# Projections of token chunks 2 and 3 placed between the attention steps of the first stage, and the last values at the start of the second

## The chip, the cores and the metric

The kernel runs on the 8 cores of one Trainium2 chip, each core on one of the 8 batch elements and with no exchange between them. The metric is device time of the slowest core, in microseconds (us). Engines are named as in the profile: PE (TensorE, matmuls), PEld (its weight loads), DVE (VectorE), ACT (ScalarE), POOL (GpSimd), SP (SyncE, which issues DMAs). A time such as 168.8 is a place in the trace, counted from the first instruction.

## The reference

One transformer layer on x of 2048 tokens by 1024 channels for each core.

```python
x = x + attn(layernorm(x))
x = x + ffn(layernorm(x))
# attn, 16 heads, R1 = 4, R2 = 8, head size 64, causal:
A1 = einsum('bnhr,bmhr->bhnm', q1, k1)      # q1, k1 = x @ Wq1.T, x @ Wk1.T: 64 columns each
A2 = einsum('bnhr,bmhr->bhnm', q2, k2)      # q2, k2: 128 columns each
attn = softmax(mask(A1 * A2 * SCALE)); out = (attn @ v) @ Wo.T + bo
# ffn, weights are int32 times 1/127, hidden size 3072:
h = silu(x @ wg.T) * (x @ wu.T); out = h @ wd.T
```

A1 times A2 is one product over 32 pairs (r, s): the kernel expands q1 and q2 of each head to 32 rows each, multiplies them elementwise, and does the same for k.

## The kernel before

Tokens are columns. They are cut into 4 chunks c of 512 tokens, and the 16 heads into 8 pairs p.

**The prologue** (L663 to L680 on PE) makes queries, keys and most values of all four chunks before any attention. For each chunk:

- `stats1` takes mean and variance by 16 matmuls with a matrix of 1/1024 (on the bf16 copy `xb` and on the squares `xsq`), `variance` and `rstd_first` finish them, POOL subtracts the mean (`centre`), DVE multiplies by 1/sigma (`normalise`, 8 steps of 128 channels) into `xn`. All this is done one chunk ahead of its use.
- `project` makes q1 and k1 (one bank), q2 and k2: 3 groups of 8 matmuls into banks 4 to 6, which ACT copies out.
- `expand` has 16 steps, a Q and a K step for each pair p. A step is two matmuls of 512 columns with matrices of ones (E), ACT copies one result (`exsc`), DVE multiplies it by the other in PSUM into `Q33` or `K33`.
- `values` puts 4 matmuls of the value projection between two steps of `expand` (2 for chunk 2, none for chunk 3). ACT evicts them into `VO`.

In the pass of chunk 3, steps 0 to 7 also carry the first two groups of maxima. Row maxima are what softmax subtracts: `maxima` makes scores with query rows on the partitions, 128 queries at a time, and DVE reduces them (`reduce_round`, L963). A group G = 8c + p has 4 rounds in chunk 0, 8 in chunk 1 and so on, and is worked two groups ahead of its use.

**The attention stages.** Stage c has 8 pairs times NK[c] = 4(c+1) key tiles, so 32, 64, 96 and 128 slots. In a slot PE issues in this order: `scores` of the slot, the first round of maxima, `weigh` of the slot before (exp(S) times V), then some *fill* units (one unit is about one matmul of 512 columns), then further rounds. ACT does the slot's exp (L888) and, once for each pair, copies the weighed sums out of PSUM (`un`, L897). DVE does `reduce_round`. The results of `maxima` go through one buffer A_PS (banks 2 and 3): the next round waits until DVE has read the last. Scores go through one buffer S_PS (banks 0 and 1), weighed sums through PV (banks 4 and 5). Banks 6 and 7 belong to the fill, taken in turn. A fill group may start when the group two before it has been read (`f_free`).

**What is filled** stands in `base_section`, and `section` adds at their due places the groups `rb`, which spread 1/sum over a pair's rows (4 small matmuls and two DVE multiplies, L1030 and L1031). Section 0 is 12 groups of values left over (`V_LATER`: 4 of chunk 2, 8 of chunk 3), 8 matmuls each. Section 1 starts with 12 groups `rest` of 4 units with no work, then the output projection `wo` of chunk 0, its layernorm, and the feed-forward of chunk 0. `share` spreads the units of a section evenly over its slots, and `done_in` tells ACT and DVE in which slot they read a group. From section 1 on, section n is the feed-forward work of chunk n - 1. The last section, after attention, is the feed-forward of chunk 3.

SP issues the loads of x and, in the stages, for each pair the transposed maxima, the sums and the load of one residual tile. POOL issues the weight tiles into a ring of 10 buffers.

## Time and profile before

| | |
|---|---|
| median of 3 runs | 1248.26 us (1246.52 to 1249.26) |
| the profiled execution | 1247.05 us |
| its span on the slowest core (core 1) | 1245.5 us |
| spans of the 8 cores | 1229.9 to 1245.5 us |
| PE, DVE, ACT, POOL busy | 1098.8, 700.6, 494.9, 306.7 us |
| mean granted TensorE clock | 0.949 to 0.968 of 2.4 GHz |
| chain of waits by engine | PE 72%, DVE 12%, issue 7%, ACT 4%, DMA 4% |

The span is one execution on one core, from its first to its last instruction. "Granted clock" 1.00 is 2.4 GHz and 0.50 is 1.2 GHz. The chain of waits follows the work that ended last back to its beginning.

### The profile page before, as it was taken

The page shows a single profiled execution, that of the slowest core. Times are in us where ns is not written, and L with a number is a line of the kernel's source. Part 1 is how long each engine was busy: PE and PEld are TensorE (multiplying, and loading weights), DVE is VectorE, ACT ScalarE, POOL GpSimd, SP SyncE. Part 2 cuts the span into 40 slices and gives each one's busy share as a digit, 9 for nine tenths or more (in the row PEclk, how much of TensorE's full clock was granted, in tenths as well). Part 3 has the DMA queues.
Part 4 walks back from the last instruction along what each step waited for, and adds up shares of the span by engine and source line. Part 5 has one row for each costly group of instructions (what it writes and reads, how often), then busy time and mean ns, then how long its engine had stood idle before and what let it go on. Part 6 is the DMA issues. An engine that isn't in the chain of part 4 may idle for free.

```text
span 1245.5 us, 19864 instructions; the slowest of 8 cores (1229.9 to 1245.5 us)
## 1 busy us (share of the span) xinstructions
PE 1098.8 (88%) x6240; PEld 436.9 (35%) x6240; DVE 700.6 (56%) x917; ACT 494.9 (40%) x636; POOL 306.7 (25%) x471
## 2 busy tenths in 40 slices
PE   2888788798999888988999888987999999889998
PEld 0333234333333333333333333332333333334443
DVE  3455757677555655666666656766777621443321
ACT  3466455244333323534443433644455545211100
POOL 1434400014222222242232221213111111242221
PEclk8899879687999999998999999999999999989999
DMA  9420512052788787739677864504222253434444
GB/s 216 112 68 1 86 39 40 19 74 49 120 130 129 113 130 165 130 70 183 131 146 145 195 136 113 104 9 131 76 87 75 79 146 110 128 127 144 145 149 130
DMA packets 70915, 136.48 MB, mean 110 GB/s; under 512 B 23264, under 2 KB 23392, under 8 KB 70560
## 3 DMA queue, kind: packets, MB, share of 16 engines
q0 software_dynamic: 41232, 107.77, 41.2%
q1 hardware_dynamic: 29584, 27.45, 8.3%
q8 instruction: 56, 0.92, 0.3%
q14 instruction: 43, 0.35, 0.1%
HBM read 142.32 MB, written 29.36 MB: 138 GB/s over the span
## 4 chain that ended last, share of the span: by engine, by line
PE 72%; DVE 12%; issue 7%; ACT 4%; DMA 4%; POOL 1%; DVEq 0%; SPq 0%; ACTq 0%; POOLq 0%
PE ps L775 25%; PE ps L788 12%; PE ps L712 10%; PE ps L693 6%; PE ps L645 5%; DVE mpart L963 5%; PE ps L753 4%; PE ps L596 2%; PE ps L729 2%; PE ps L629 1%; DMA xf<-xT 1%; DVE xn L954 1%; PE ps L659 1%; DMA dcol<-un 1%; DVE h L1055 1%
## 5 line engine op out<-in xcount | busy, mean ns | idle before, releaser
L963 DVE TENSOR_REDUCE mpart<-ps 128x2 f32<-128x1024 f32 (+2 forms) x320 | 340.6, 1064 | 220.2 <-PE ps L645 140.3
L888 ACT ACTIVATE Pt<-ps 128x1024 bf16<-128x1024 f32 (+1 forms) x320 | 286.5, 895 | 401.9 <-PE ps L693 231.7
L775 PE MATMUL ps<-xn,ring 128*128 128x512 bf16 x1536 | 374.2, 383 | 30.4 <-DVE actg L1050 13.8
L775 PEld LDWEIGHTS ps<-xn,ring 128*128 128x128 bf16 x1536 | 146.6, 98 | 222.1 <-issue 66.5
L788 PE MATMUL ps<-h,ring 128*128 128x512 bf16 x768 | 185.9, 389 | 5.5 <-DVE h L1055 3.9
L562 POOL DMA_DIRECT2D ring<-wscr x187 | 100.4, 538 | 350.2 <-PE ps L775 222.7
L712 PE MATMUL ps<-Pt,VO 128*128 128x512 bf16 (+3 forms) x640 | 179.7, 364 | 0.0
L645 PE MATMUL ps<-K,Q 33*128 33x512 bf16 (+3 forms) x640 | 119.0, 365 | 45.2 <-DVE mpart L963 44.5
L693 PE MATMUL ps<-Q,K 33*128 33x512 bf16 (+3 forms) x640 | 118.3, 366 | 9.0 <-ACT Pt L888 6.7
L1050 DVE SCALAR_TENSOR_TENSOR actg<-th,ps 128x512 f32<-128x512 f32 x96 | 65.7, 685 | 86.1 <-ACT th L920 86.1
L788 PEld LDWEIGHTS ps<-h,ring 128*128 128x128 bf16 x768 | 75.2, 100 | 98.0 <-issue 17.6
L920 ACT ACTIVATE th<-ps 128x512 f32<-128x512 f32 x96 | 57.3, 597 | 125.2 <-PE ps L775 124.8
L1055 DVE SCALAR_TENSOR_TENSOR h<-actg,ps 128x512 bf16<-128x512 f32 x96 | 65.7, 684 | 26.5 <-PE ps L775 25.4
L693 PEld LDWEIGHTS ps<-Q,K 33*128 33x128 bf16 x640 | 31.6, 93 | 137.1 <-issue 137.1
L564 POOL DMA_DIRECT2D ring<-wgT x40 | 21.3, 533 | 187.6 <-PE ps L753 117.5
L712 PEld LDWEIGHTS ps<-Pt,VO 128*128 128x128 bf16 x640 | 39.8, 99 | 77.7 <-issue 66.3
L1059 DVE TENSOR_TENSOR resid<-resid,ps 128x512 f32<-128x512 f32 x32 | 21.9, 685 | 78.6 <-PE ps L788 78.4
L753 PE MATMUL ps<-attn,ring 128*128 128x512 bf16 x256 | 62.8, 390 | 0.6 <-DVE resid L1035 0.3
L531 POOL TENSOR_TENSOR cen<-resid,mean 128x512 f32<-128x512 f32 x32 | 42.2, 1332 | 76.4 <-DVE xn L1047 65.1
L645 PEld LDWEIGHTS ps<-K,Q 33*128 33x128 bf16 x640 | 34.1, 95 | 74.7 <-issue 74.5
L659 PE MATMUL ps<-maskrhs_sb,masklhs_sb 64*128 64x64 bf16 x1024 | 59.9, 196 | 0.0
L659 PEld LDWEIGHTS ps<-maskrhs_sb,masklhs_sb 64*128 64x128 bf16 x1024 | 49.1, 100 | 19.1 <-issue 3.5
(76 smaller groups left out, 845.9 us busy)
## 6 DMA issues: line engine op xcount, KB each, us to landing
ring<-wscr POOLq DMA_DIRECT2D x187, 256.0 KB, 3.5
wscr<-ring POOLq DMA_DIRECT2D x80, 256.0 KB, 6.1
ring<-wgT POOLq DMA_DIRECT2D x40, 256.0 KB, 5.6
ring<-wuT POOLq DMA_DIRECT2D x40, 256.0 KB, 5.6
ring<-wdT POOLq DMA_DIRECT2D x40, 256.0 KB, 5.4
xf<-xT SPq DMA_DIRECT2D x8, 1024.0 KB, 10.3
resid<-xT SPq DMA_DIRECT2D x32, 256.0 KB, 7.7
out<-resid SPq DMA_DIRECT2D x32, 256.0 KB, 4.3
```

Source lines behind the costliest of these rows:

```text
L562: e.dma_start(out=ring[slot], in_=wscr[k // 2][:, k % 2, :]).then_inc(ld_ring[slot], 16)
L645: mm = e.matmul(to[:, hh * 512:hh * 512 + wd], Q33[c][p][p0:p0 + 33, qt * 128:(qt + 1) * 128], K33[p][p0:p0 + 33, rd * 512:rd * 512 + wd], ...
L659: mm = e.matmul(to[:, c0:c0 + 64], masklhs_sb[r, m0:m0 + 128], maskrhs_sb[r, kind * 64:kind * 64 + 64], start=False, stop=(half == 1))
L693: mm = e.matmul(S_PS[:, hh * 512 + off:(hh + 1) * 512], K33[p][p0:p0 + 33, i * 128:(i + 1) * 128], Q33[c][p][p0:p0 + 33, off:512], start=T ...
L712: mm = e.matmul(PV[:, hh * 512 + off:(hh + 1) * 512], VO[:, v0:v0 + 128], Pt[n % 2][:, hh * 512 + off:(hh + 1) * 512], start=(i == 0), sto ...
L753: mm = e.matmul(fb, ring[t % RING][:, k * 128:(k + 1) * 128], attn[k], start=(k == 0), stop=(k == 7))
L775: mm = e.matmul(fb, ring[t % RING][:, k * 128:(k + 1) * 128], xn2[k], start=(k == 0), stop=(k == 7))
L788: mm = e.matmul(fb, ring[t % RING][:, k * 128:(k + 1) * 128], h[8 * j + k], start=(j == 0 and k == 0), stop=(j == 2 and k == 7))
L888: e.activation(Pt[n % 2].rearrange("p (a t) -> p a t", a=2)[:, :, off:512], S_PS.rearrange("p (a t) -> p a t", a=2)[:, :, off:512], AF.Exp ...
L963: e.reduce_max(mpart[G % 2].rearrange("p (a x) -> p a x", a=2)[:, :, qt * 4 + rd:qt * 4 + rd + 1], frm.rearrange("p (a t) -> p a t", a=2)[ ...
L1050: e.scalar_tensor_tensor(act_g[m % 2], th[m % 2], 1.0, fb, ALU.add, ALU.mult).then_inc(f_sem(key), 1)
L1055: e.scalar_tensor_tensor(h[m], act_g[m % 2], 63.5, fb, ALU.mult, ALU.mult).then_inc(f_sem(key), 1)
```

## The change

Only chunks 0 and 1 (`NFIRST` = 2) are now projected, expanded and given values in the prologue. After the pass of chunk 1 the prologue has `stats1(3)` and `project(2)`, and stage 0 begins. The first two groups of maxima move from the pass of chunk 3 to steps 4 to 11 of the pass of chunk 1. Stage 0 gets a fill that is written slot by slot (`slots_of_section0`):

- `ex`: `expand` for chunks 2 and 3, in halves of 256 tokens: 32 halves for each chunk, two or three in a slot. The two products of a half share one bank. ACT copies columns 0 to 255 and DVE multiplies by columns 256 to 511. In its slot DVE reads a half one unit late, so the last half of a slot is read by DVE in the next slot, after that slot's maximum.
- `val`: the 8 value groups of chunk 2, whole, in 8 of the slots, between the first and second half of the slot.
- `pj`: the three projections of chunk 3, in slots 14, 15 and 16, which have no `ex`.
- `normalise` of chunk 3 on DVE in slots 5 to 12, and its `rstd_first` on ACT in slot 3.

The 8 value groups of chunk 3 take the place of the 12 `rest` groups at the head of section 1. `project` now takes the 8 channel blocks in the outer loop and the three weights in the inner one. `xb` has a buffer for each chunk, the tiles in SBUF are laid out anew, the 8 residual tiles of chunk 0 are loaded together at the start of stage 1, and `ident` is loaded at the start.

```diff
-V_FIRST = {0: range(8), 1: range(8), 2: range(4), 3: range(0)}
-V_LATER = [(2, u) for u in range(4, 8)] + [(3, u) for u in range(8)]
-N_VFIRST = 20
+NFIRST = 2
+V_LATER = [(c, u) for c in range(NFIRST, NCH) for u in range(8)]
...
+def slots_of_section0():
+    slots = [[] for _ in range(NS[0])]
+    val = [("val", 2, u, 8, 8) for u in range(8)]
+    ex = {c: [("ex", c, m, 2, 1) for m in range(32)] for c in (2, 3)}
+    for n in range(NS[0]):
+        if n >= 8 and n % 4 == 0:
+            slots[n].append(("rb", 0, n // 4 - 2, 4, 1))
+        if n in PJ_SLOTS:
+            slots[n].append(("pj", 3, n - PJ_SLOTS[0], 8, 8))
+            continue
+        e = ex[2] if n < PJ_SLOTS[0] else ex[3]
+        count = 3 if n in EX3_SLOTS else 2
+        slots[n].append(e.pop(0))
+        if n in VAL_SLOTS:
+            slots[n].append(val.pop(0))
+        slots[n] += [e.pop(0) for _ in range(count - 1)]
+    return slots
+
+RSTD_SLOT = 3
+APP_SLOT = 5
+PJ_SLOTS = (14, 15, 16)
+EX3_SLOTS = (3, 7, 11, 13, 23, 27)
+VAL_SLOTS = (2, 5, 8, 10, 18, 21, 24, 28)
...
-        s += [("rest", c, k, 0, 4) for k in range(12)]
+        s += [("val", 3, u, 8, 8) for u in range(8)]
...
-        end = at + (late if alone else 0)
+        end = at + (late if alone else min(late, 1) if kind == "ex" else 0)
...
-                    if c == 0:
-
-                        e.wait_ge(ex_mul, 64)
-                        load_resid(0, p)
+                    if c == 1 and p == 0:
+
+                        wait_bank_read(e, ("ex", 3, 30))
+                        wait_bank_read(e, ("ex", 3, 31))
+                        for m in range(8):
+                            load_resid(0, m)
...
+                if c == 3:
+
+                    e.wait_ge(a_red, 8)
...
-                for n in range(3):
...
+                for k in range(8):
+                    e.wait_ge(p_app, 8 * c + k + 1)
+                    for n in range(3):
...
-            for c in range(NCH):
+            for c in range(NFIRST):
                 project(c)
...
+                    if c == 1 and 4 <= j < 12:
+
+                        if j == 4:
+                            e.wait_ge(ld_mask, 48)
+                            e.wait_ge(p_var, 3)
+                        maxima((j - 4) // 4, j % 4, na, S_PS)
                         na += 1
+            stats1(3)
+            project(2)
...
+                if n == 0:
+                    e.wait_ge(pj_ev, 9)
...
+                            e.matmul(fb[:, 0:256], (Eq1_sb if j % 2 == 0 else Ek1_sb)[:, cs],
+                                     q1k1[:, t0:t0 + 256], start=True, stop=True)
+                            e.matmul(fb[:, 256:512], E2_sb[:, cs], (q2 if j % 2 == 0 else k2)[:, t0:t0 + 256],
+                                     start=True, stop=True).then_inc(exh_mm, 1)
...
+                    e.wait_ge(exh_copy, k + 1)
+                    if j % 2 == 0:
+                        e.tensor_mul(Q33[c][j // 2][:, t0:t0 + 256], exq[k % 4], fb[:, 256:512]
+                                     ).then_inc(f_sem(key), 1)
```

PE in stage 0, before, in slots 6 and 7 (pair 1, key tiles 2 and 3). L693 are scores, L659 masks, L645 a round of maxima, L712 the weighing, L729 value matmuls:

```order
L693 MATMUL ps<-Q_0_1_52,K_1_44 128x256 x2
L659 MATMUL ps<-maskrhs_sb,masklhs_sb 128x64 x4
L645 MATMUL ps<-K_3_46,Q_0_3_54 128x384 x2
L659 MATMUL ps<-maskrhs_sb,masklhs_sb 128x64 x4
L712 MATMUL ps<-Pt_112,VO 128x384 x2
L729 MATMUL ps<-wv_191,xn_188 128x512 x3
L693 MATMUL ps<-Q_0_1_52,K_1_44 128x128 x2
L659 MATMUL ps<-maskrhs_sb,masklhs_sb 128x64 x4
L645 MATMUL ps<-K_3_46,Q_0_3_54 128x512 x2
L659 MATMUL ps<-maskrhs_sb,masklhs_sb 128x64 x4
L712 MATMUL ps<-Pt_111,VO 128x256 x2
L729 MATMUL ps<-wv_191,xn_188 128x512 x3
```

The same two slots on PE in the changed kernel. L735, L699, L685 and L756 are what L693, L659, L645 and L712 were, and L787 and L789 are the two products of a half (`Eq`, `Ek` and `E` are the matrices of ones):

```order
L735 MATMUL ps<-Q_0_1_52,K_1_44 128x256 x2
L699 MATMUL ps<-maskrhs_sb,masklhs_sb 128x64 x4
L685 MATMUL ps<-K_3_46,Q_0_3_54 128x384 x2
L699 MATMUL ps<-maskrhs_sb,masklhs_sb 128x64 x4
L756 MATMUL ps<-Pt_107,VO 128x384 x2
L787 MATMUL ps<-qk_186,Eq_sb 128x256
L789 MATMUL ps<-qk_187,E_sb 128x256
L787 MATMUL ps<-qk_186,Ek_sb 128x256
L789 MATMUL ps<-qk_188,E_sb 128x256
L735 MATMUL ps<-Q_0_1_52,K_1_44 128x128 x2
L699 MATMUL ps<-maskrhs_sb,masklhs_sb 128x64 x4
L685 MATMUL ps<-K_3_46,Q_0_3_54 128x512 x2
```

Where three value matmuls stood, two halves stand, four matmuls of 256 columns.

DVE in the same part of stage 0, before, from the first group of maxima of the stage on. L963 are the reductions (one in each slot), L971 closes a group, L1011 and L1015 invert the sums:

```order
L963 TENSOR_REDUCE mpart_201<-ps 128x2 x4
L971 TENSOR_REDUCE mneg_203<-mpart_201 128x8
L963 TENSOR_REDUCE mpart_202<-ps 128x2 x4
L971 TENSOR_REDUCE mneg_204<-mpart_202 128x8
L1011 RECIPROCAL dinv_209<-dcol_207 128x8
L1015 CAST dexp_96<-dinv_209 128x512
```

DVE in the changed kernel in slots 4 to 7. L1049 are the reductions, L1116 and L1119 the multiplies of the halves, L1040 is `normalise` of chunk 3, L1057, L1098 and L1102 are what L971, L1011 and L1015 were:

```order
L1049 TENSOR_REDUCE mpart_205<-ps 128x2
L1116 TENSOR_TENSOR Q_2_2_69<-exsc_189,ps 128x256 x2
L1049 TENSOR_REDUCE mpart_205<-ps 128x2
L1040 TENSOR_TENSOR xn_192<-xf_174,rstd_1_198 128x512
L1119 SCALAR_TENSOR_TENSOR K_2_45<-ps,cells_sb,exsc_190 128x256 x2
L1049 TENSOR_REDUCE mpart_205<-ps 128x2
L1040 TENSOR_TENSOR xn_192<-xf_174,rstd_1_198 128x512
L1116 TENSOR_TENSOR Q_2_3_70<-exsc_189,ps 128x256 x2
L1049 TENSOR_REDUCE mpart_205<-ps 128x2
L1057 TENSOR_REDUCE mneg_207<-mpart_205 128x8
L1098 RECIPROCAL dinv_212<-dcol_210 128x8
L1102 CAST dexp_108<-dinv_212 128x512
```

Between two reductions DVE now has two multiplies and in these slots a `normalise` step. Of the two multiplies the first belongs to the last half of the slot before.

## Rows read from the trace of the kernel before

**Rows 1.** Windows, core 1: start:end, length, busy by engine, clock, DMA, GB/s

```profile
80.90:107.00 26.10, 21.85 (x98) 8.73 (x96) 19.53 (x25) 19.73 (x30) 15.79 (x10) 1.00 0.00 1
107.00:115.80 8.80, 8.80 (x41) 4.06 (x42) 0.00 (x0) 1.79 (x3) 0.00 (x0) 1.00 0.01 2
115.80:168.80 53.00, 38.85 (x168) 12.09 (x166) 36.03 (x51) 26.21 (x43) 17.65 (x20) 0.83 0.39 62
168.80:246.30 77.50, 67.45 (x582) 30.66 (x584) 47.94 (x72) 34.91 (x51) 0.00 (x0) 0.83 0.17 32
```

**Rows 2.** Timeline, first pass and a projection: start, length, engine, line, tiles

```profile
35.69 0.69 DVE L954 TENSOR_TENSOR xn<-xf,rstd 128x512 bf16<-128x512 f32 x1
...
36.52 6.34 PE L596 MATMUL ps<-xn,wqk 128*128 128x512 bf16 x17 [0.81 <-DVE xn L954]
...
39.44 1.91 ACT L834 ACTIVATE xsq<-xf 128x2048 bf16<-128x2048 f32 x1 [13.46 <-DMA xf<-xT]
...
42.96 0.60 ACT L859 ACTIVATE qk<-ps 128x512 bf16<-128x512 f32 x1 [0.64 <-PE ps L596]
...
46.16 0.38 PE L609 MATMUL ps<-qk,Eq_sb 128*128 128x512 bf16 x1
...
72.26 5.34 PE L596 MATMUL ps<-xn,wqk 128*128 128x512 bf16 x24 [1.16 <-DVE K L996]
```

**Rows 3.** Groups by line, 0 to 190: count, busy us, mean ns, idle before

```profile
L996 DVE SCALAR_TENSOR_TENSOR K<-ps,cells_sb,exsc 128x512 bf16<-128x512 f32 x32 | 23.8, 745 | 7.4 <-ACT exsc L868 7.4
L868 ACT ACTIVATE exsc<-ps,cells_sb 128x512 bf16<-128x512 f32 x32 | 22.0, 689 | 16.4 <-PE ps L612 16.4
L994 DVE TENSOR_TENSOR Q<-exsc,ps 128x512 bf16<-128x512 bf16 x32 | 21.8, 683 | 48.8 <-ACT exsc L865 48.6
L865 ACT ACTIVATE exsc<-ps 128x512 bf16<-128x512 f32 x32 | 19.0, 595 | 19.7 <-PE ps L609 19.7
```

**Rows 4.** Timeline, stage 0, slot 11 and the start of slot 12

```profile
190.46 0.23 PE L693 MATMUL ps<-Q,K 33*128 33x128 bf16 x2
...
190.80 0.22 PE L659 MATMUL ps<-maskrhs_sb,masklhs_sb 64*128 64x64 bf16 x4
...
191.14 1.23 DVE L963 TENSOR_REDUCE mpart<-ps 128x2 f32<-128x1024 f32 x1
...
192.51 0.23 PE L645 MATMUL ps<-K,Q 33*128 33x128 bf16 x2
...
192.54 0.17 DVE L971 TENSOR_REDUCE mneg<-mpart 128x8 bf16<-128x8 f32 x1 [0.18 <-DVE mpart L963]
...
193.29 0.42 DVE L963 TENSOR_REDUCE mpart<-ps 128x2 f32<-128x256 f32 x1
```

**Rows 5.** Timeline: a reduction of 512, exps and the copy of sums

```profile
147.33 0.69 DVE L963 TENSOR_REDUCE mpart<-ps 128x2 f32<-128x512 f32 x1
...
178.20 1.02 ACT L888 ACTIVATE Pt<-ps 128x1024 bf16<-128x1024 f32 x1 [1.34 <-PE ps L659]
...
179.12 1.02 ACT L897 ACTIVATE un<-ps 128x1024 f32<-128x1024 f32 x1
...
183.30 0.39 ACT L888 ACTIVATE Pt<-ps 128x256 bf16<-128x256 f32 x1 [0.93 <-PE ps L659]
```

**Rows 6.** Parts of stage 0 (columns as in rows 1)

```profile
177.60:214.70 37.10, 34.36 (x357) 17.23 (x356) 24.62 (x42) 21.98 (x32) 0.00 (x0) 1.00 0.24 40
214.70:225.00 10.30, 6.85 (x68) 3.28 (x67) 7.35 (x12) 4.74 (x7) 0.00 (x0) 1.00 0.21 38
225.00:246.30 21.30, 17.48 (x93) 6.45 (x95) 13.08 (x17) 4.87 (x8) 0.00 (x0) 0.52 0.07 15
```

**Rows 7.** Timeline, stage 1: the first output projection, and two slots further on

```profile
257.84 1.57 PE L753 MATMUL ps<-attn,ring 128*128 128x512 bf16 x3
...
266.23 0.23 PE L693 MATMUL ps<-Q,K 33*128 33x128 bf16 x2
...
269.43 0.39 PE L693 MATMUL ps<-Q,K 33*128 33x512 bf16 x2
```

## What the change was predicted to do

> **What bounds the kernel now.** I read the engine table first: PE is busy 88% of the span, and the chain of waits runs 72% over PE. Then the windows by stage, since the change touches only the part before 246.3. There PE is not the steady limit. In the pass of chunk 1 (80.9 to 107.0) PE is busy 21.9 of 26.1 us and DVE 19.5. In the part that the change mostly takes away (115.8 to 168.8) PE is busy 38.9 of 53.0, at a clock of 0.83. In stage 0 PE shows 67.5 of 77.5 and DVE 47.9 [rows 1]. The timeline of stage 0 shows why neither is full: maxima and reduction alternate through one buffer. In slot 11 the scores start at 190.46, DVE starts its reduction at 191.14, ends it at 192.37, and only at 192.51 does PE issue the next round [rows 4]. Everything that stands on PE or DVE inside this loop lengthens the slot. The question is whether what leaves the prologue fits beside this loop or lies in it.
>
> **Before stage 0.** Four terms.
>
> *First pass.* Now the last 17 matmuls of `project(0)` wait for the last `normalise` and take 6.3 us at the lower clock; `expand` starts at 46.16 [rows 2]. With the blocks in the outer loop 3 matmuls are left. But `stats1(1)` then waits for the squares of chunk 1, which end at 39.44 + 1.91 = 41.35 whatever PE does, and 8 matmuls follow (1.8 us by the 0.22 us a matmul of rows 2). ACT also reads the projections only after those squares, 3 times 0.6, to 43.2. So `expand` starts near 43.2: **-2.9**. Bounds: -1 (clock still low in those 8) and -4.
>
> *Pass of chunk 1 with maxima.* DVE gets 8 reductions, 2 x (0.42 + 0.69 + 0.95 + 1.23) = 6.6, and 0.3 for closing them [rows 4, 5], where the 0.95 is set between 0.69 and 1.23. DVE was busy 19.5 of 26.1, and its idle time lies mostly in steps without `normalise`, while most of the reductions fall on steps with it. I take **+6**, of 3 to 9.
>
> *What goes.* After that pass stats and one projection follow (8.8 us) in both kernels. Then 53.0 us of the old prologue are gone [rows 1]: **-53.0**.
>
> *Start of stage 0.* The three copies of `project(2)` stand ahead of the first exp on ACT, and weighing and fill wait for them: 3 x 0.6 less 0.6 of overlap, **+1.2**.
>
> Stage 0 begins near 168.8 - 53.0 - 2.9 + 6 = 118.9, and in sum **-48.7**.
>
> **Stage 0, slot by slot.** What comes in: 64 halves, 8 groups of values instead of 12, 3 projections, 8 `normalise` steps. A half on DVE reads 256 columns. Bounds are half of the whole one (0.34 and 0.37 [rows 3]) and the whole. The nearest row is the reduction of 256 at 0.42 against 0.69 for 512 [rows 4, 5]: halving saves 0.27. So 0.42 for Q and 0.75 - 0.27 = 0.48 for K, mean 0.45, and 29 us for 64 where 32 whole ones cost 23. On ACT a half is 0.39 [rows 5] to 0.48. By the Trainium skill (VectorE: DVE Perf Modes, "The TRN2 errata"), which gives a fixed 120 cycles plus one for each element out of PSUM, a half would be an estimated 0.39 and the stage 4 us shorter; the reductions here lie 0.03 over that rule.
>
> The loop of a slot with two halves: DVE reads the last half of the slot before and frees its bank; 0.14 later (192.37 to 192.51) PE issues this slot's last half, 0.22 (two matmuls of 256); scores and maxima until DVE starts, 0.68 (190.46 to 191.14; narrower scores go with wider maxima, so the sum stays); the reduction, mean 0.82; the waiting half, 0.45 [rows 4, 5]. Sum 2.31. Four slots of a pair: 9.2, plus closing a group 0.35, the weighing of 512 columns that stands after the fill in the pair's second slot 0.43, and 0.7 because exp and `un` take ACT 2 x 1.02 in the first slot while the first half waits behind them [rows 5]: 10.7. Before, the same loop without halves sums to 1.64, and 20 slots took 37.1 us or 1.86 each [rows 6], so the method is, if anything, short.
>
> Pairs 0 to 5: 6 x 10.7 = 64.2. Six value groups lie between freeing a bank and the last half, in the loop: 6 x 8 x 0.22 = 10.4. Five third halves at 0.5 (one more bank turn), 2.5. Eight `normalise` between reduction and half: 0.69 each less 0.1 of overlap between neighbours [rows 2], 4.8. Five inversions of sums: 0.92 from 192.37 to 193.29 [rows 4], less the 0.35 counted, 2.9. `rb` mostly beside the wait for ACT, 1. The three slots of projections have no half in the loop, -1. Sum 84.8.
>
> Pairs 6 and 7 have two rounds a slot, one of 1024 at 1.23 and one of 0.82 in the mean. The loop is half 0.45, hop 0.14, half on PE 0.22, second round 0.19 and 0.30 to DVE, 0.82, hop 0.14, first round 0.51, 1.23: 4.0 a slot, 32 for 8. With closings and weighings 1.6, two value groups 3.5, inversions 1.1, `rb` and a third half 1.1: 39.3.
>
> That is 124 at full clock. Now the clock. In 177.6 to 214.7 PE shows 93% busy and 1.00, in 214.7 to 225.0 it shows 67% and still 1.00, and after that 0.52 to the end of the stage [rows 6]. The new stage has about 58 us of PE columns in 124 where the old had 45 in 77.5, so PE is thinner than before throughout. Of the loop some 43 us are PE columns and would double: 0.60 a slot in 32 slots, 3 for the second rounds, 3 for weighing, 13.8 for values, 4 for longer drains. I take the lower clock for a third of them, as before (0.83): +14. Stage 0 takes **138**, against 77.5: **+60.5**.
>
> The Trainium skill (TensorE: Matmul & The Clock Gate, "A second HAM failure mode") tells of short idle times between groups that cycle through PSUM banks, at which the clock goes back and forth between its two levels. That is this stage's pattern; rows 6 agree in the old pairs 6 and 7.
>
> **Stage 1.** 64 value matmuls replace 48 empty units. Before, the first 4.5 slots took 257.84 - 246.3 = 11.5 us; filled slots take 269.43 - 266.23 = 3.2 [rows 7]. Now 64 units at 10.95 a slot fill 5.9 slots, 18.9, against 11.5 + 1.4 x 3.2 = 16.0. The other 58 slots get 0.25 unit more, 58 x 0.25 x 0.22 = 3.1. **+6**; bounds 0 (all in idle time) and 14 (64 x 0.22). The 8 residual loads, now issued together, are first wanted some 6 slots later, 19 us: I put nothing on them, and 2 us at most if they hold up the turned maxima that SP issues behind them. `xb`, `ident` and the new addresses cost nothing: nobody waited there.
>
> **Sum.** 1247.05 - 48.7 + 60.5 + 6 = 1264.9, in terms of the profiled execution, whose span is 1245.5 with 1.55 around it; the median lies 1.2 above it. I say **1265**.
>
> **Rivals.**
>
> *The lower clock holds for most of stage 0.* For: the old stage stayed at it for its last 21 us [rows 6]. Against: 8 value groups and 3 projections are dense stretches. At four fifths of the 43 us the stage takes 158, total 1285 (1275 to 1292).
>
> *Balance.* The clock stays full and the slots come out as summed or 5% better, 119: total 1247 - 48.7 + 41.5 + 6 = 1246 (1242 to 1253). For: 177.6 to 214.7 ran at 1.00. Against: that stretch was denser.
>
> *DVE packs (the side of faster).* The loop is not serial, because DVE reads halves while PE prepares the next round. DVE has 47.9 + 29 + 4.8 = 82 us of work in the stage; at the share of 0.75 that it reached in the pass of chunk 1 [rows 1] the stage takes 109, total 1247 - 48.7 + 31.5 + 5 = 1235 (1228 to 1242). It decides once the stage is under 118, where the sum crosses 1245. For: the prologue passes, with two engines and two banks in the same way. Against: there two pairs of banks served whole steps, and here the last half waits for the reduction by the order on DVE.
>
> *The prologue does not shrink by the 53*, since `stats1(3)` or the squares hold it: 1275, nothing in the trace speaks for it.
>
> **Chances.** Forecast (1253 to 1275) 0.45; low clock 0.15; balance 0.17; DVE packs 0.20; the last 0.03. The range for 8 in 10 is 1239 to 1282. A measurement of this kernel can tell 0.2% (2.5 us) from no change. Faster: the packed case and a fifth of balance, 0.24; same, 0.09; slower 0.67.
>
> **What would show it.** The first scores near 119 (right within 5). Plain slots of stage 0 at 2.3 to 2.9 us, with DVE's last half just ahead of PE's next half in the waits; DVE busy near 60% there. Value slots longer by 1.7. The clock in stage 0 under 0.9. First scores of stage 1 near 257. The first output projection some 19 us after them. From stage 2 on nothing differs. I am wrong if plain slots take under 2.1, or if the first scores come after 125.

## The result, and the profile after

| | before | after |
|---|---|---|
| median | 1247.39 us (1246.3 to 1249.26) | 1283.17 us (undisturbed runs 1281.05 to 1284.68) |
| span of the slowest core | 1245.5 us (core 1) | 1280.9 us (core 7) |
| spans of the 8 cores | 1229.9 to 1245.5 us | 1266.4 to 1280.9 us |
| mean granted TensorE clock | 0.949 to 0.968 | 0.932 to 0.939 |

The changed kernel takes 1.0284 times as long, 95% interval 1.0263 to 1.0305: slower, by 36 us. One further run of it, at 1394.84 us, was disturbed and is left out. The forecast was 1265 us with a range up to 1282: the sign was right, the size was not. It cost 36 us and not 17.

Where the time went is read from the first scores of each slot (medians of the 8 cores; a pair is four slots of stage 0):

| | start of stage 0 | pairs 0 to 7 of stage 0 | stage 0 | stage 1, first and second half | stage 2 | stage 3 |
|---|---|---|---|---|---|---|
| before | 169.7 | 8.8 6.8 7.5 7.5 7.3 8.0 14.1 17.4 | 77.4 | 103.6, 126.6 | 279.9 | 298.6 |
| after | 116.0 | 14.0 17.8 23.5 15.7 12.7 17.4 23.4 24.7 | 149.1 | 117.8, 129.5 | 278.2 | 301.9 |

So -53.7 before stage 0, +71.7 in it, +14.2 and +2.9 in stage 1, and +1.6 behind it (-1.7 in stage 2, +3.3 in stage 3): +36.7, where the medians of the runs differ by 35.8. The prologue gave a little more than was hoped for. Stage 0 nearly doubled, and stage 1 lost 17 us where 6 were forecast.

The page's clock strip shows when: slices 5 to 8 lie in stage 0, slice 9 mostly, and none of them stands at full clock (6, 6, 7, 5, 7). Below it, windows of core 7 (columns as in [rows 1]), stage 0 from 116.7 to 267.8.

```profile
PEclk9998667579799999998999999998999999989999
```

```profile
105.00:116.70 11.70, 11.35 (x54) 4.99 (x56) 4.10 (x7) 5.08 (x8) 3.71 (x4) 1.00 0.02 4
116.70:150.20 33.50, 22.83 (x163) 9.59 (x163) 15.62 (x31) 16.08 (x33) 6.12 (x6) 0.72 0.02 3
150.20:189.40 39.20, 30.18 (x183) 12.64 (x182) 19.62 (x38) 15.35 (x29) 5.99 (x12) 0.63 0.29 44
189.40:202.10 12.70, 9.05 (x89) 4.79 (x88) 7.77 (x15) 7.05 (x13) 0.55 (x1) 1.00 0.73 127
202.10:219.60 17.50, 12.34 (x89) 5.24 (x90) 8.45 (x17) 7.57 (x15) 0.00 (x0) 0.71 0.02 3
219.60:243.00 23.40, 15.93 (x95) 6.29 (x96) 12.43 (x21) 8.37 (x17) 0.00 (x0) 0.59 0.01 2
243.00:267.80 24.80, 17.00 (x100) 6.58 (x96) 13.56 (x22) 7.81 (x15) 0.00 (x0) 0.50 0.01 2
116.70:267.80 151.10, 107.33 (x705) 45.12 (x704) 77.46 (x143) 62.22 (x119) 12.67 (x18) 0.66 0.15 24
```

The clock is 0.66 over the stage, where it was 0.83 before [rows 1]. No engine is full: PE is busy 71%, DVE 51%, ACT 41%. One pair, 189.4 to 202.1, ran at 1.00, and it took 12.7 us. It is the pair that follows the three projections.

The value groups meet the low clock most directly. Timeline of core 7, a plain slot with two halves and a slot with a value group (start, length, engine, line, tiles, in brackets the idle time before and its releaser):

```profile
142.85 0.96 DVE L1049 TENSOR_REDUCE mpart<-ps 128x2 f32<-128x768 f32 x1 [4.80 <-PE ps L699]
...
144.33 0.75 DVE L1116 TENSOR_TENSOR Q<-exsc,ps 128x256 bf16<-128x256 bf16 x2
...
144.89 0.27 PE L787 MATMUL ps<-qk,Ek_sb 128*128 128x256 bf16 x1 [1.49 <-DVE Q L1116]
...
148.63 0.87 DVE L1119 SCALAR_TENSOR_TENSOR K<-ps,cells_sb,exsc 128x256 bf16<-128x256 f32 x2
...
149.26 0.37 PE L787 MATMUL ps<-qk,Eq_sb 128*128 128x256 bf16 x1 [2.95 <-DVE K L1119]
...
154.10 3.57 PE L795 MATMUL ps<-wv,xn 128*128 128x512 bf16 x8 [0.71 <-DVE attn L1128]
...
157.47 0.42 PE L787 MATMUL ps<-qk,Ek_sb 128*128 128x256 bf16 x1
...
159.04 0.69 DVE L1049 TENSOR_REDUCE mpart<-ps 128x2 f32<-128x512 f32 x1 [4.43 <-PE ps L699]
```

PE's half at 144.89 and at 149.26 waits for DVE's half of the slot before: the loop of the forecast. At 154.10 eight value matmuls take 3.57 us where they take 1.8 at full clock (8 x 0.22 [rows 2]), and DVE's next reduction has idled 4.43 us behind them. The waits of the whole stage on the same core say the same (total us, times, longest):

```profile
DVE mpart L1049 <- PE ps L699: 56.8, 28, 5.5
PE ps L787 <- DVE K L1119: 16.1, 11, 3.1
PE ps L787 <- DVE Q L1116: 13.1, 15, 1.6
```

DVE waits for PE and PE for DVE, by turns, and neither packs. The groups by line, stage 0 of core 7:

```profile
L795 PE MATMUL ps<-wv,xn 128*128 128x512 bf16 x64 | 26.8, 595 | 6.3 <-DVE K L1119 2.3 <-DVE attn L1128 2.1 <-DVE Q L1116 1.9
...
L1119 DVE SCALAR_TENSOR_TENSOR K<-ps,cells_sb,exsc 128x256 bf16<-128x256 f32 x31 | 14.7, 480 | 3.7 <-ACT exsc L983 3.7
L1116 DVE TENSOR_TENSOR Q<-exsc,ps 128x256 bf16<-128x256 bf16 x32 | 13.1, 416 | 7.3 <-ACT exsc L981 7.1
```

64 value matmuls take 26.8 us, 0.42 each. The 96 in stage 0 of the kernel before took 31.4 (core 1), or 0.33 each. The halves cost DVE 0.42 and 0.48, as forecast.

### The profile page after: what moved, and what is told of

Same layout as the page of the kernel before. It is cut to its first block, busy times and chain, and to the rows that moved or that the text cites. A ratio compares the mean times of both kernels' runs of the same rounds, so it can differ in the third digit from the quotient of the medians.

```text
span 1280.9 us, 20179 instructions; the slowest of 8 cores (1266.4 to 1280.9 us)
## 1 busy us (share of the span) xinstructions
PE 1114.4 (87%) x6304; PEld 446.7 (35%) x6304; DVE 701.4 (55%) x949; ACT 499.9 (39%) x668; POOL 304.2 (24%) x471
## 4 chain that ended last, share of the span: by engine, by line
PE 72%; DVE 11%; issue 7%; DMA 4%; ACT 3%; POOL 1%; SPq 0%; DVEq 0%; ACTq 0%; POOLq 0%
PE ps L841 25%; PE ps L854 11%; PE ps L756 10%; PE ps L735 6%; PE ps L685 5%; DVE mpart L1049 5%; PE ps L819 4%; PE ps L795 3%; DMA xf<-xT 3%; PE ps L699 1%; PE ps L669 1%; DVE actg L1147 1%; DVE xn L1144 1%; PE ps L830 1%; ACT Pt L959 1%
## 5 line engine op out<-in xcount | busy, mean ns | idle before, releaser
L1049 DVE TENSOR_REDUCE mpart<-ps 128x2 f32<-128x1024 f32 (+2 forms) x320 | 340.7, 1065 | 268.0 <-PE ps L685 142.7
L841 PEld LDWEIGHTS ps<-xn,ring 128*128 128x128 bf16 x1536 | 147.2, 99 | 224.1 <-issue 70.1
L756 PE MATMUL ps<-Pt,VO 128*128 128x512 bf16 (+3 forms) x640 | 183.6, 371 | 0.0
L685 PE MATMUL ps<-K,Q 33*128 33x512 bf16 (+3 forms) x640 | 118.9, 366 | 46.4 <-DVE mpart L1049 45.8
L735 PE MATMUL ps<-Q,K 33*128 33x512 bf16 (+3 forms) x640 | 119.0, 368 | 5.7 <-ACT Pt L959 5.2
L854 PEld LDWEIGHTS ps<-h,ring 128*128 128x128 bf16 x768 | 75.0, 99 | 98.1 <-issue 17.8
L735 PEld LDWEIGHTS ps<-Q,K 33*128 33x128 bf16 x640 | 31.5, 94 | 131.1 <-issue 131.1
L756 PEld LDWEIGHTS ps<-Pt,VO 128*128 128x128 bf16 x640 | 40.2, 100 | 77.1 <-issue 66.4
L699 PE MATMUL ps<-maskrhs_sb,masklhs_sb 64*128 64x64 bf16 x1024 | 60.2, 198 | 0.0
L685 PEld LDWEIGHTS ps<-K,Q 33*128 33x128 bf16 x640 | 34.0, 96 | 71.1 <-issue 70.8
L699 PEld LDWEIGHTS ps<-maskrhs_sb,masklhs_sb 64*128 64x128 bf16 x1024 | 49.4, 102 | 20.3 <-issue 5.1
```

The source lines that it names most:

```text
L685: mm = e.matmul(to[:, hh * 512:hh * 512 + wd], Q33[c][p][p0:p0 + 33, qt * 128:(qt + 1) * 128], K33[p][p0:p0 + 33, rd * 512:rd * 512 + wd], ...
L699: mm = e.matmul(to[:, c0:c0 + 64], masklhs_sb[r, m0:m0 + 128], maskrhs_sb[r, kind * 64:kind * 64 + 64], start=False, stop=(half == 1))
L735: mm = e.matmul(S_PS[:, hh * 512 + off:(hh + 1) * 512], K33[p][p0:p0 + 33, i * 128:(i + 1) * 128], Q33[c][p][p0:p0 + 33, off:512], start=T ...
L756: mm = e.matmul(PV[:, hh * 512 + off:(hh + 1) * 512], VO[:, v0:v0 + 128], Pt[n % 2][:, hh * 512 + off:(hh + 1) * 512], start=(i == 0), sto ...
L841: mm = e.matmul(fb, ring[t % RING][:, k * 128:(k + 1) * 128], xn2[k], start=(k == 0), stop=(k == 7))
L854: mm = e.matmul(fb, ring[t % RING][:, k * 128:(k + 1) * 128], h[8 * j + k], start=(j == 0 and k == 0), stop=(j == 2 and k == 7))
```

## The experiments

The theory after the result: stage 0 is longer than summed because the clock is low in two thirds of it and not in a third, and it is low because the loop through DVE leaves PE waiting in nearly every slot. The rivals: the loop itself costs more than summed and the clock is only its shadow; the value groups are the cost; the loss in stage 1 comes from its values or from its residual loads.

### Keep PE busy: zero matmuls

Four matmuls with a weight of zeros are added in 22 slots of stage 0, into the weighed sums.

```diff
+if c == 0 and i > 0 and u == first and s not in PJ_SLOTS:
...
+for z in range(4):
+    e.matmul(PV[:, (z % 2) * 512:(z % 2) * 512 + 512], zero_sb, wv_sb[0][:, 0:512],
+             start=(i == 1), stop=(i == 1))
```

> Changed kernel, plus work for PE alone: in stage 0, in the slots of a pair's second to fourth key tile, PE issues 4 matmuls of 512 columns with a weight of zeros into the weighed sums (they add nothing) just before the fill unit at which it waits for a bank. That is 21 slots, 84 matmuls, 18 us of PE at 2.4 GHz. Theory C (the clock): stage 0 took 151 us on the slowest core and not 124 because its mean clock was 0.65 and the value groups ran at 0.50; the zero matmuls lie in PE's idle time, the clock stays near 1.00, the value groups fall from 3.6 to 1.9 us, stage 0 falls to 125 to 138, the time to about 1262 (1255 to 1272). Theory L (the serial loop of PE, DVE and ACT was underpriced and the clock is only its companion): PE columns are added to a loop that is bound by DVE, stage 0 stays at 148 to 165, the time at 1280 to 1295.

Measured: 1269.16 us, 1.0184 times before (1.0166 to 1.0202). Stage 0 takes 135.3, 14 us less than in the changed kernel, though PE got 19 us more to do: the trace has 88 zero matmuls, 22 slots and not 21 (88 x 0.22). Core 0, stage 0:

```profile
116.00:251.50 135.50, 102.03 (x779) 47.95 (x792) 77.78 (x145) 62.36 (x120) 12.77 (x18) 0.89 0.16 27
```

The clock is 0.83 to 0.90 on the eight cores, where it was 0.66 to 0.68. What that does to the same work shows in the second matmul of the 64 halves: first the changed kernel (core 7), then this one (core 0).

```profile
L789 PE MATMUL ps<-qk,E_sb 128*128 128x256 bf16 x64 | 22.9, 359 | 0.0
```

```profile
L791 PE MATMUL ps<-qk,E_sb 128*128 128x256 bf16 x64 | 18.7, 294 | 0.0
```

Work was added, nothing was removed, and the stage got shorter: the clock is a cause of its own. The ranges of the first theory for the stage and for the time both hold.

### DVE reads the last half in its own slot

In the changed kernel DVE reads the last half of a slot one slot later, behind the next reduction. Here it reads it in the slot in which PE issues it.

```diff
-        end = at + (late if alone else min(late, 1) if kind == "ex" else 0)
+        end = at + (late if alone else 0)
```

> Changed kernel with one edit: DVE reads the last half of a slot in that slot and not one unit late, so ahead of the next slot's reduction. Theory L (the loop: DVE frees the last half's bank only after the next reduction, PE issues its own last half after that, and only then the next maxima): PE's wait for that bank goes, a slot loses 0.5 to 1 us, stage 0 falls from 151 to 125 to 135 and the time to 1260 to 1268. Theory O (the order is right as it is): the reduction now waits for ACT's copy of the last half, PE's next maxima wait for the reduction, and stage 0 stays within 5 us, 1278 to 1288. Theory C (the clock decides): a gain only as far as the clock comes back, 1270 to 1283.

Measured: 1260.09 us, 1.0119 times before (1.0099 to 1.0139), 23 us under the changed kernel by the medians and 21 by the two ratios, with one line. Stage 0 takes 129.5. The first window is of the changed kernel and the second of this one, both core 5, stage 0:

```profile
116.00:265.00 149.00, 104.93 (x699) 44.49 (x700) 77.44 (x143) 61.95 (x118) 12.65 (x18) 0.67 0.15 24
```

```profile
116.00:245.00 129.00, 94.83 (x696) 44.37 (x695) 74.84 (x140) 60.68 (x117) 13.34 (x18) 0.74 0.17 28
```

PE has the same matmuls. Of the 20 us, 10.1 are PE's busy time (the same work at 0.74 instead of 0.67) and 9.9 its idle time (44.1 to 34.2). By this account the loop and the clock each gave half; since idle time lowers the clock and the clock lengthens the loop, no run parts them more sharply. The ranges of the theory of the loop hold for the stage and for the time. The wait moved: DVE's wait for maxima is 9.3 us in all (55.5 on this core before), and now DVE waits for ACT's copy of a half:

```profile
DVE Q L1116 <- ACT exsc L981: 24.6, 15, 4.3
DVE K L1119 <- ACT exsc L983: 13.8, 12, 4.3
DVE mpart L1049 <- PE ps L699: 9.3, 7, 3.8
```

### Values of chunk 2 and of chunk 3 left out

Seven of eight matmuls of each value group of stage 0 (first run) or of stage 1 (second run) are left out, with their place in the order kept.

```diff
+if c == 2 and k < 7:
+    yield
+    continue
...
+start=(k == 0 or c == 2), stop=(k == 7))
```

In the second run `c == 3` stands in both places.

> Changed kernel in which each value group of chunk 2 in stage 0 has 1 of its 8 matmuls (7/8 of these values are left out; slots and evictions stay): 56 matmuls of 512 columns less in stage 0. Theory C: they run at 1.2 GHz and lie in the loop, 56 x 0.43 = 24 us less, if the clock is low anyway; the plain slots then stay low or get lower. Time 1257 to 1265. Theory L with full clock as priced: 56 x 0.22 = 12 us, 1269 to 1274. If value groups lie beside the loop: under 5 us, 1278 or more.

Measured: 1267.11 us, 1.0168 times before (1.0149 to 1.0187), stage 0 134.0. Core 6, stage 0:

```profile
115.80:249.80 134.00, 88.60 (x640) 38.69 (x640) 78.02 (x145) 62.82 (x118) 12.26 (x17) 0.61 0.15 27
```

The stage is 15 us shorter for 56 matmuls less, 0.27 each, more than the 0.22 of full clock and less than the 0.43 of the low one. The time of the kernel falls between the two ranges that were expected. The reason is in the same row: without them the clock fell further, to 0.61 (0.58 to 0.61 on the eight cores), and the other work took longer. The 64 second matmuls of the halves, 22.9 us above, take on this core:

```profile
L789 PE MATMUL ps<-qk,E_sb 128*128 128x256 bf16 x64 | 24.3, 381 | 0.0
```

PE's idle time stayed (44.4 to 45.3 us on this core) and its busy time fell by 16.3: the value groups stand on the path, not beside it.

> Changed kernel in which each value group of chunk 3 at the head of stage 1 has 1 of its 8 matmuls (7/8 of these values are left out, the units stay as empty as the rest units of before). It prices the move into stage 1, where the kernel after is 17 us longer and 6 were forecast. If the 17 us are these matmuls at the lower clock: 56 x 0.43 = 24, less what they cover, 12 to 18 us less, 1265 to 1271. If they are the 0.22 each: 12 us, 1271. If stage 1 is longer for another reason (residual loads together, another place of the fill against the slots): under 6 us, 1277 to 1283, and stage 1 stays 10 us over the kernel before.

Measured: 1277.17 us, 1.0237 (1.021 to 1.0263). Only 6 us: stage 1's first half goes from 117.8 to 111.1. That is half of what the half lost against before (103.6), and the second half keeps its 129.4. So most of the loss in stage 1 is not the time of these matmuls; the section on the prediction goes on with it.

### Both helps together, twice

If two edits each save time, their sum tells whether they saved the same time. First, zero matmuls with the last half first:

> Changed kernel with both edits of the two earlier runs: DVE reads the last half in its own slot, and the zero matmuls stand before the fill unit at which PE waits (84 of 512 columns in stage 0). Apart they took stage 0 from 149.1 to 129.5 and to 135.3 us (median of the cores). If clock and loop are two causes, the gains add in part: stage 0 at 118 to 125, time 1250 to 1256. If they are one cause (PE waits less, so the clock is up, or the other way round), or if the zeros no longer fall in idle time since PE waits less, stage 0 stays at 128 to 135 and the time at 1259 to 1268.

Measured: 1272.75 us, 1.0207 (1.0188 to 1.0225), slower than either alone and above both ranges that were expected. Stage 0 takes 138.0. Core 5:

```profile
116.50:254.50 138.00, 108.02 (x785) 52.52 (x784) 76.19 (x141) 61.90 (x118) 12.91 (x18) 0.81 0.16 26
```

PE's busy time is 13 us above that of the last half first alone, at a clock of 0.81 instead of 0.74. Alone the zeros took 13 us out of PE's idle time (44 to 31, medians of the cores), here only 4 (34 to 30): with the better order they find less idle time to fill, and their own cost is larger than what the clock returns.

Second, the last half first with the values of chunk 2 left out:

> The two edits that helped most, together: DVE reads the last half of a slot in that slot, and 7 of the 8 matmuls of each value group of chunk 2 are left out of stage 0 (those values are then wrong). Alone the first took 23 us off the changed kernel and the second 16. What is left in stage 0 beside the old work is then the 64 halves, three projections and eight `normalise`. If the two savings are separate (the order on DVE was one cost, the value groups between the halves another), stage 0 takes about 129.5 - 15 = 114.5 and the kernel 1244 us (1241 to 1247). If both only fought the same thing, the lower clock, the second brings little after the first, as the zero matmuls did: stage 0 123 to 128, 1253 to 1259 us. In the first case the 64 halves with their projections cost 114.5 - 77.4 = 37 us, about what the half change with 32 halves paid.

Measured: 1254.25 us, 1.0059 (1.0041 to 1.0078). Stage 0 takes 121.0, between the two expectations for it; the time is that of the second. Core 0:

```profile
116.10:237.10 121.00, 85.65 (x638) 40.10 (x637) 75.39 (x140) 61.50 (x117) 12.88 (x18) 0.64 0.19 30
```

Alone the values were worth 15 us of stage 0, behind the other edit only 8.5, with the clock back from 0.74 to 0.64. The 64 matmuls were busy for 26.8 us in the changed kernel and, by this row, for 23.5 with the last half first:

```profile
L795 PE MATMUL ps<-wv,xn 128*128 128x512 bf16 x64 | 23.5, 532 | 4.1 <-DVE attn L1128 4.1
```

The 56 that are left out are 7/8 of it, 23.5 and 20.6 us. They gave 15 and 8.5: a third of their price stayed behind in the one case, over half in the other, while the clock fell. Nor does it repair the change: with nearly all values of chunk 2 gone and the better order, the stage still is 43.6 us longer than before, and the kernel is no faster than before.

### Half of the change, with the better order

Only chunk 3 moves into the stages: 32 halves and the 8 value groups of chunk 3 in stage 0, with no projections or `normalise` there, and DVE reading the last half in its own slot.

```diff
-NFIRST = 2
+NFIRST = 3
...
-        s += [("val", 3, u, 8, 8) for u in range(8)]
+        s += [("rest", c, k, 0, 4) for k in range(12)]
```

> Half of the change: only chunk 3 is moved. Chunks 0 to 2 are projected, expanded and given values in the prologue, the first maxima are made in the pass of chunk 2, and project(3) ends the prologue. Stage 0 has 32 halves of chunk 3 (one in a pair's first slot, two in the third, one in the fourth, all read by DVE in their own slot) and the 8 value groups of chunk 3, each spread over three slots as 2, 3 and 3 matmuls, where the kernel before had 12 groups. Stage 1 starts with the 12 rest groups as before. Theory D (the price is the number of DVE steps and of dense value groups in the loop of a slot, against idle time of the prologue): stage 0 starts near 147, takes 80 to 90 us, stage 1 as before, time 1228 to 1240, faster than both. Rival (any half in the loop costs as much as in the changed kernel, 149.1 - 77.4 = 72 us for 64 halves, so 36 for 32): stage 0 takes 105 to 113 us, time 1253 to 1262.

Measured: 1255.8 us, 1.0078 (1.0063 to 1.0094). Stage 0 starts at 147.2 and takes 109.8, and stage 1's halves are 103.0 and 125.1, no longer than before. 32 halves cost 109.8 - 77.4 = 32 us, with 4 value groups less than before; the prologue gave 22.5. The rival expectation holds. It is the same bad bargain as the whole change (71.7 for 64), 1 us a half with all that comes beside it. The waits of stage 0 (core 2) show the remaining links:

```profile
DVE mpart L1024 <- PE ps L681: 30.1, 16, 6.3
DVE Q L1090 <- ACT exsc L958: 13.9, 10, 1.8
PE ps L773 <- DVE attn L1102: 11.0, 6, 2.4
```

A value group (L773) waits until DVE has read `rb` from its bank; a half waits on DVE for ACT, which has the exp and `un` first.

### The kernel before, with one part each

The first takes over from the change only the loop order of `project` (blocks outside, the three outputs inside):

```diff
-for n in range(3):
-    for k in range(8):
+for k in range(8):
+    for n in range(3):
```

> Kernel before with one part of the change: project takes the 8 channel blocks in the outer loop and the 3 weights in the inner. Theory: expand of chunk 0 starts at 43.1 and not at 46.2, the rest is the same, 2 to 4 us less: 1243 to 1245. Rival: the later passes wait for something fixed (the load of x), or the three copies that now come together at the end of a projection cost the later passes the same again: 1246 to 1250.

Measured: 1240.5 us, 0.9959 times before (0.9943 to 0.9975). It beats both kernels, by more than was expected. The first scores of stage 0 come at 166.1 instead of 169.7; the two kernels below, whose prologue is the old one, have them at 168.8 and 168.7, so the edit gives 2.6 to 3.6 of the 5 us there. The rest is not traced to a cause. Timeline of the first pass:

```profile
36.77 0.81 PE L595 MATMUL ps<-xn,wqk 128*128 128x512 bf16 x3 [0.59 <-DVE xn L954]
...
40.86 1.55 ACT L859 ACTIVATE qk<-ps 128x512 bf16<-128x512 f32 x3
41.13 1.02 PE L581 MATMUL ps<-xb,avg_sb 128*128 128x512 bf16 x4 [1.82 <-POOL xb L515]
...
42.85 0.38 PE L609 MATMUL ps<-qk,Eq_sb 128*128 128x512 bf16 x1
```

Only 3 matmuls are left behind the last `normalise`, and `expand` starts at 42.85 instead of 46.16 [rows 2].

The second adds zero matmuls to the kernel before, in pairs 6 and 7 of stage 0. From the middle of pair 6 on its clock is 0.52 [rows 6]:

> Kernel before with work for PE alone in pairs 6 and 7 of stage 0: in the second to fourth slot, ahead of the second round of maxima, where PE waits for DVE, 4 matmuls of 512 columns with a weight of zeros into the weighed sums (24 in all, 5 us at 2.4 GHz). In before the clock stands at 0.52 from 225.0 to 246.3. Theory C: they keep the clock up, pair 7 falls from 17.4 towards pair 6's 14.1 us, and the first slots of stage 1 run at 1.00 too: 3 to 6 us less in all, 1241 to 1244. Rival: they cost what they take and the clock falls all the same: 1246 to 1253.

Measured: 1245.72 us, 0.9994 (0.9982 to 1.0007): nothing. The clock of pair 7 did rise, from 0.50 to 0.90 on six of the cores, and the pair went from 17.4 to 16.6; pair 6, which had 0.90 already, went from 14.1 to 16.2. So here the zeros cost as much as the clock gave back.

The third issues the residual loads together, as the changed kernel does:

> The kernel before with one edit: the eight residual loads of chunk 0, which SP issues one by one at the pairs of stage 0, are issued together at the first pair of stage 1, as the changed kernel does (a little later there). It prices the bundle by itself. My prediction put nothing on it, and 2 us at most: 1247 to 1249 us against 1247.4, with stage 1's first half at 103 to 105. The rival: a part of the 7 us that stage 1's first half of the changed kernel takes beyond its values comes from these loads (the first residual wanted late, or SP's maxima turned behind them): first half 106 to 111, 1250 to 1255 us.

Measured: 1246.88 us, 0.9999 (0.9985 to 1.0013), stage 1's first half 103.6, and every pair of its slots within 0.1 of before. The bundle costs nothing in the kernel before. The half change above issues its loads together too.

## Why the prediction went wrong

**Before stage 0: right, with two terms off that cancel in part.** Forecast -49.9 for the start of the stage, measured -53.7. `project` in the new order was to let `expand` start at 43.2; it starts at 43.10 on core 7. The medians of the cores go from 46.9 to 42.5, so the first pass gave 4.4 where 2.9 were summed; about 1 of it is scatter, as two more kernels with the old prologue have 45.6 and 45.8. The pass of chunk 1 with the reductions in it was put at +6, of 3 to 9. From its first matmul of `expand` to the end of the statistics and the projection behind it the old kernel takes 34.7 us and the new one 38.8, on every core: +4.1.

**The loop through DVE: right in kind, in its direction and at full clock.** The waits and the timeline show its links where they were said to be: PE's half 0.14 behind DVE's, halves of 0.42 and 0.48. At full clock the size stands too, as far as some pairs can show it. Pair 4 ran at 1.00 and took 12.7 us on every core. By the terms of the prediction it comes to 10.7, one value group 1.8, one inversion of sums 0.6 and 0.3 less for the slot with a projection and no half: 12.8. Pair 0 ran at 0.99 on cores 1 and 5 and took 13.3, where the terms give 13.0 (10.7, a value group, a third half), or 14.2 with the wait for the copies. With the zero matmuls pairs 1 and 5 ran at 1.00 on some cores: 15.3 and 14.2, where the terms give 14.8 and 13.6 without zeros. Pairs 6 and 7, 39.3 of the 124, never ran at full clock, so the sum as a whole is not shown. The signs named beforehand were met in part: plain slots of pairs 0 to 5 took 1.9 to 3.8 us and not 2.3 to 2.9, and DVE was busy 51% and not 60%.

**The clock's share of stage 0: the step that failed.** It was set at a third of the 43 us of PE columns in the loop, "as before (0.83)", though the same paragraph found PE thinner than before throughout. The mean was 0.66. Between levels of 0.50 and 1.00 that means the lower one in two thirds of the time. Two thirds of 43 us is 28 instead of 14, and 124 + 28 = 152. The eight cores took 147.3 to 151.1, so this estimate of the size fits; that it fits so closely is in part luck, since the 124 is not shown as a whole. The method was right, and the number that went into it was copied from a denser stage.

The rival with the low clock in four fifths gave 158 for the stage, 9 us above the median of 149.1, and 1285 (1275 to 1292) for the kernel, which holds the measured time. It was the better account of the clock, but its total came out by luck too: it was 9 us too long in stage 0 and 11 us too short in stage 1. Its argument against itself, that value groups are dense stretches and would bring the clock back, held only in part: the group at 154.10 ran at the low clock to its end, while the pair behind the three projections ran at 1.00, and without the value groups the clock fell further (0.61).

The windows of core 7 read 0.72, 0.63, 1.00, 0.71, 0.59 and 0.50: the clock goes back and forth, with the low level as the longer part. The Trainium skill (TensorE: Matmul & The Clock Gate, "A second HAM failure mode") tells of a clock that goes back and forth when PE is idle for short times between groups of matmuls that go through PSUM banks. By that rule the changed stage is such a case, and its trace agrees. The old pairs 6 and 7, which the prediction took for another, show no such pattern: there rows 6 have 0.52 over the last 21 us, one long stretch at the low level. The experiments show that the clock is a cause (zero matmuls, 14 us) and that the loop is what feeds it (last half first, 20 us of stage 0, by the account above half of them through the clock).

**Stage 1: mis-sized by as much.** Forecast +6 with a bound of 14, measured +17: a miss of 11 us, where stage 0 with its +1.2 at the start was missed by 10 (61.7 forecast, 71.7 measured). The value groups were to fill 5.9 slots in 18.9 us; the first output projection comes at 294.12 on core 7, 26.4 us after the stage began. The first slot alone takes 7.4 us, where a filled slot was put at 3.2. Timeline and windows of core 7:

```profile
271.29 3.89 PE L795 MATMUL ps<-wv,xn 128*128 128x512 bf16 x9
...
274.78 1.30 SPq L472 DMA_DIRECT2D resid<-xT  x3
```

```profile
270.00:275.00 5.00, 5.00 (x17) 2.26 (x15) 2.50 (x3) 1.02 (x1) 0.00 (x0) 0.52 0.06 8
275.00:280.00 5.00, 5.00 (x31) 2.08 (x31) 1.25 (x2) 3.21 (x4) 0.00 (x0) 1.00 0.63 121
...
320.00:330.00 10.00, 5.97 (x46) 2.08 (x46) 6.91 (x10) 5.81 (x8) 3.05 (x3) 0.80 0.03 5
330.00:340.00 10.00, 7.83 (x32) 2.43 (x31) 8.82 (x10) 2.53 (x3) 5.08 (x4) 0.52 0.00 0
```

What the excess is, two runs tell together. The run without most values of chunk 3 keeps the changed kernel's places of the fill: 111.1 and 129.4 in the two halves. The half change has the empty `rest` groups at the head of the stage: 103.0 and 125.1, as before or less. It has the same new addresses, issues the eight residual loads together, and begins the stage at the low clock too. The first row is of its first four slots (core 7), the second of those of the run without values (core 7), then a line of each:

```profile
255.88:265.20 9.32, 8.09 (x44) 2.51 (x41) 6.68 (x11) 5.12 (x5) 0.00 (x0) 0.50 0.16 42
```

```profile
264.90:278.27 13.37, 10.10 (x48) 3.45 (x44) 7.26 (x11) 7.83 (x11) 0.00 (x0) 0.50 0.37 92
```

```profile
262.61 3.66 SPq L457 DMA_DIRECT2D resid<-xT  x8
```

```profile
270.49 0.61 PE L735 MATMUL ps<-Q,K 33*128 33x512 bf16 x2 [1.34 <-DVE attn L1131]
```

So neither the loads nor the addresses nor the clock at the start make the loss. It comes with the value groups in the place of the `rest` groups. Their matmuls account for 6.7 us, a net figure: with them the clock is back at 1.00 after the first slot, without them it stays at 0.50 through all four. The other 7.5 us of the first half and the 2.8 of the second come with their turns at a bank, as at 270.49, where PE stands 1.34 us until DVE has read `rb` from the bank that the next value group wants (a `rest` group wants none), and with the later places that they give to all fill behind them: against before, slots 44 and 45 take 2.0 us more, 52 and 53 3.7 to 4.2 more. The half that DVE reads one slot late is worth about 0.9 of it (the first half is 116.9 with the last half first). How the rest divides is not shown. Slots 52 and 53 lie in the stretch of chunk 0's layernorm, 320 to 340 above. The kernel before has such a stretch too, at earlier slots (core 1):

```profile
286.00:296.00 10.00, 6.43 (x40) 2.14 (x40) 8.20 (x10) 5.36 (x7) 4.06 (x3) 0.57 0.03 5
296.00:306.00 10.00, 9.21 (x43) 2.91 (x42) 7.64 (x12) 4.74 (x5) 4.64 (x5) 0.75 0.08 5
```

The prediction priced the matmuls and nothing for bank turns and places. Why the layernorm costs more where it now lies is not settled, nor are the 3.3 us of stage 3 traced to a cause.

**Rivals that fell.** DVE did not pack: it was busy 51% of stage 0. The case for it was that the loop is not serial; the better order loosens the loop, and even then DVE reaches 58% (74.84 of 129), since it waits for ACT instead. Balance needed a full clock. The prologue did shrink.

**What stays open.** What the 64 halves would cost at full clock throughout was not reached by any kernel. With the better order and an eighth of the values the stage is 43.6 us longer than before, at a clock of 0.64; as the old stage had 12 value groups in it, the halves, projections and `normalise` together cost more than that.

## What to carry to other kernels

That two engines which alternate in a loop both have idle time does not make work beside that loop free: it makes the loop longer, PE thinner, and the clock then raises the price of everything in that stage, the dense parts too. When you sum such a stage, do not take the clock's share from the stage as it was; estimate it anew from how thin PE will be, and give the range both ends. Price a group not only by its matmuls but by its turn at a bank and by where it puts the work behind it; in stage 1 that was more than the matmuls. Work taken out again also gives back less than its own price, here two thirds of it or less than half, since the clock falls further. And take a large change apart before judging it: its smallest part, a loop order in the first pass, gained 0.4%, while the change as a whole lost 36 us.

## What the runs showed of the hardware that was not expected

- More work can be faster. 88 matmuls of 512 columns with zero weights raised the clock of a stage from 0.66-0.68 to 0.83-0.90 and shortened it by 14 us. The same in a stage with less idle time lost 8.5 us (129.5 to 138.0), and 24 of them in two pairs of the kernel before changed nothing, though the clock of the second rose from 0.50 to 0.90.
- A dense group did not get the full clock at once: 8 matmuls of 512 columns behind sparse slots took 3.57 us, all at the low clock, and 9 at the start of stage 1 took 3.89.
- Work left out slows what stays: without 56 matmuls the same 64 matmuls of 256 columns took 24.3 us and not 22.9, as the clock fell from 0.66-0.68 to 0.58-0.61.
- The order in which DVE reads two things, with no change in the work of any engine, moved 21 to 23 us.
